# A thought chain's steps set into other places, and its four result rows broadcast through memory

## The chip, the cores and the metric

The kernel runs on one core of a Trainium2 chip. The metric is the time of one execution in device microseconds. The times are a median of runs; the profile is one further execution of the same program, taken by the hardware profiler. The engines are TensorE (PE; its weight loads are PEld), VectorE (DVE), ScalarE (ACT), GpSimd (POOL) and SyncE (SP), which here issues all DMAs.

## What is computed

Four sequences of 1024 rows of 256 go through attention with a window (16 heads of 128, 4 key heads, the newest 64 keys and the first 32), a normalization, a feed-forward block and a normalization. The feed-forward block is where the change lies:

```python
x_norm = layer_norm(x, in_gamma, in_beta)
thought = x_norm[:, -1, :] @ agg_w + agg_b          # 4 rows, one of each sequence
for _ in range(4):
    t = layer_norm(thought, pn_gamma, pn_beta)
    t = gelu(t @ d1_w + d1_b)                        # 256 -> 1024
    thought = thought + (t @ d2_w + d2_b)            # 1024 -> 256
broadcast = (thought @ bc_w + bc_b)[:, None, :]      # one row for a whole sequence
gate = sigmoid(x @ gate_w + gate_b)
out = layer_norm(x + gate * broadcast, out_gamma, out_beta)
```

The thought chain is a serial chain on four rows, the last ones of the four sequences after attention. Every row of the output needs its result.

## The kernel before

The 4096 rows are cut into eight chunks of 512. Chunks 0 to 3 are the second halves of the four sequences, chunks 4 to 7 the first halves. A chunk is 16 quads; a quad is one of four key groups by one of four blocks of 128 rows. Per quad TensorE makes scores (L472) and transposes the quad before it (L488); VectorE takes row maxima (L625), ScalarE exponentiates (L849) and copies the transposed probabilities (L857), TensorE multiplies by the values (L501), and VectorE transposes and normalizes that (L632 to L636). Projections of queries and keys run ahead (L439, pj): TensorE projects, VectorE rotates (L620, L621), two DMAs swap halves (rope_s<-rope_t), GpSimd adds (L997). In quads 0 and 2 of four there are two projections, in places A and B, in quads 1 and 3 one, in place A.

All that is not attention is cut into named steps, set by hand into places A, B and C of a quad (the dictionaries at the top of the file). Every engine walks through the quads and the places in the same order, does its part of each step there, then its part of that place's projection. TensorE's values step comes after the projection of place A, VectorE's normalization of the quad before after the rotation of place A. GpSimd adds a projection one place later. On ScalarE the copy of the transposed probabilities and the exponentials of a quad stand ahead of all its places.

Most steps of TensorE write one PSUM bank, `misc`. The steps in PE_STEPS are numbered; before step number idx TensorE waits for `misc_read` of idx, which VectorE counts up when it has read the step before.

The steps:
- OT0, OT1: transposes of the attention output; ScalarE makes e_hi, VectorE e_lo (L697). OP0, OP1: output projection, VectorE adds y (L702). BN0, BN1: statistics on VectorE, root on GpSimd. NM0, NM1: normalization on ScalarE (L872) to x1. X1T0, X1T1, G0, G1: transposes of x1, the gate's projection, z on VectorE (L716), tanh on ScalarE. These belong to the chunk before the one in whose quads they stand.
- XT0, XT1, XTE: transposes of the next chunk's input; ScalarE makes x_hi (L894, L896), VectorE x_lo (L694). V0, V1: its values; ScalarE copies v_low (L887), VectorE adds (L681, L683).
- Chunk 4 ("thought") carries the chain. TX: input normalization of the four rows (L656 to L663), with GpSimd's root (L1010, L1012). TN, TT, TU: TensorE transposes the four rows (L552), VectorE copies t_t (L759). TA: the first product (L555). TH: first layer (L559), VectorE adds the bias to hid (L767), ScalarE applies Gelu (L919), for which it loads another table, and loads the exponential's again after it. TD: VectorE transposes hid (L670), TensorE makes the second layer (L565), VectorE copies its four quarters (L769). TS: TensorE folds the quarters (L567), VectorE adds them to the thought (L772) and normalizes it for the next step (th_norm, which waits for the root on GpSimd in its middle). TB0, TB1: the broadcast, as products of 128 equal rows (L572); VectorE reads them to bc_sb (L782).
- FA to FE: the last part of a finished chunk; FA0 and FA1 read bc_sb first. They begin in chunk 5.

tail_rows (L334, L335) loads the four rows. SP waits for a step's semaphore inside its one queue, so what stands behind waits too.

## Time and profile before

| | us |
|---|---|
| median of 3 runs | 734.03 |
| lowest and highest | 727.71, 734.75 |
| the profiled execution | 730.49 |
| its span, first to last instruction | 728.6 |

Busy shares of the span: PE 86%, PEld 69%, DVE 75%, ACT 53%, POOL 48%. The mean granted clock of TensorE is 0.947 of the full one. The profile's times count from the first instruction. An instruction's idle time is the gap before it on its engine, with what ended it. Matmul records overlap, as they are pipelined.

### The profile page before, as it was taken

The numbers are of one execution on the slowest core, as the hardware profiler recorded it, in microseconds if no ns is written. First come the engines' busy times: TensorE is split into PE (matmuls) and PEld (weight loads), VectorE is DVE, ScalarE is ACT, GpSimd is POOL, SyncE is SP. The second block draws the span as 40 slices with busy tenths as digits, with TensorE's granted clock in tenths as the row PEclk, the third lists the DMA queues.
The fourth block names the chain that finished last, engine by engine and source line by source line (L and its number), as shares of the span: only waits on it lengthen the run. The fifth ranks groups of instructions, "written<-read, shape, count | busy, mean of one in ns | idle before, by whom it ended". The sixth has DMA issues, their size and how long they took to land.

```text
span 728.6 us, 14152 instructions
## 1 busy us (share of the span) xinstructions
PE 623.6 (86%) x4728; PEld 505.8 (69%) x4760; DVE 550.0 (75%) x1368; ACT 389.0 (53%) x972; POOL 346.1 (48%) x476
## 2 busy tenths in 40 slices
PE   5777999989999999999977899898998899886661
PEld 4655788878888888777755567786677687675451
DVE  5465778877887788768866676979897879888745
ACT  2235555655566556655635563665666655646732
POOL 1235345433443344324423223857676657857653
PEclk9788999999999999999999999999999989999865
DMA  6554566655544554455333253335743346434001
GB/s 182 138 140 123 145 153 147 163 154 153 129 117 108 132 127 106 112 158 133 90 85 74 64 127 74 80 95 129 157 117 82 99 99 145 103 87 131 30 14 43
DMA packets 76196, 82.78 MB, mean 114 GB/s; under 512 B 29911, under 2 KB 48986, under 8 KB 76126
## 3 DMA queue, kind: packets, MB, share of 16 engines
q1 hardware_dynamic: 76126, 81.90, 45.6%
q8 instruction: 38, 0.62, 0.3%
q14 instruction: 32, 0.26, 0.1%
HBM read 23.92 MB, written 7.61 MB: 43 GB/s over the span
## 4 chain that ended last, share of the span: by engine, by line
PE 46%; DVE 24%; DMA 10%; ACT 6%; issue 6%; POOL 3%; SPq 3%; another core or an unknown queue 0%; DVEq 0%; ACTq 0%; POOLq 0%
PE pj L439 18%; DMA rope_s<-rope_t 10%; PE s_ps L472 8%; DVE rope_t L620 5%; DVE rope_c L621 5%; PE misc L439 5%; PE pt_ps L488 4%; PE pv_ps L501 3%; DVE neg_max L625 2%; ACT d_w L872 2%; POOL q_sb L997 2%; DVE fstats L641 2%; SPq L297 2%; ACT prob L849 2%; PE misc L547 2%
## 5 line engine op out<-in xcount | busy, mean ns | idle before, releaser
L997 POOL TENSOR_TENSOR q_sb<-rope_c,rope_s 128x512 f32<-128x512 f32 x128 | 164.0, 1282 | 200.8 <-DMA rope_s<-rope_t 151.3
L849 ACT ACTIVATE prob<-s_ps,neg_max 128x128 f32<-128x128 f32 x512 | 146.2, 371 | 79.3 <-DVE neg_max L625 78.8
L620 DVE TENSOR_TENSOR rope_t<-pj,rope_sb 128x512 f32<-128x512 f32 (+1 forms) x192 | 117.8, 614 | 82.9 <-PE pj L439 51.3
L439 PE MATMUL pj<-x_hi,w_hi 128*128 128x512 f32 (+2 forms) x384 | 159.3, 415 | 13.6 <-DVE x_lo L694 5.6
L472 PE MATMUL s_ps<-k_sb,q_sb 128*128 128x128 f32 x1024 | 143.3, 285 | 2.6 <-issue 2.0
L857 ACT COPY prob_t<-pt_ps 128x512 f32<-128x512 f32 x128 | 75.0, 586 | 129.1 <-PE pt_ps L488 128.8
L439 PE MATMUL pj<-x_lo,w_hi 128*128 128x512 f32 (+2 forms) x384 | 142.6, 371 | 0.0
L439 PE MATMUL pj<-x_hi,w_lo 128*128 128x512 f32 (+2 forms) x384 | 142.1, 370 | 0.0
L472 PEld LDWEIGHTS s_ps<-k_sb,q_sb 128*128 128x128 f32 x1024 | 131.8, 198 | 9.8 <-issue 5.9
L621 DVE TENSOR_TENSOR rope_c<-pj,rope_sb 128x512 f32<-128x512 f32 (+1 forms) x192 | 116.7, 608 | 0.0
L439 PEld LDWEIGHTS pj<-x_hi,w_hi 128*128 128x128 f32 x384 | 74.9, 195 | 35.4 <-issue 12.5
L625 DVE TENSOR_REDUCE neg_max<-s_ps 128x4 f32<-128x512 f32 x128 | 87.0, 680 | 8.2 <-remote 4.2
L488 PE MATMUL pt_ps<-id_f,prob 128*128 128x128 f32 x512 | 79.7, 279 | 7.7 <-ACT prob L849 6.0
L439 PEld LDWEIGHTS pj<-x_hi,w_lo 128*128 128x128 f32 x384 | 74.6, 194 | 11.4
L439 PEld LDWEIGHTS pj<-x_lo,w_hi 128*128 128x128 f32 x384 | 75.2, 196 | 5.7
L501 PE MATMUL pv_ps<-prob_t,v_sb 128*17 128x128 f32 x1024 | 54.0, 283 | 26.8 <-ACT prob_t L857 21.7
L488 PEld LDWEIGHTS pt_ps<-id_f,prob 128*128 128x128 f32 x512 | 61.9, 144 | 12.9 <-ACT prob L849 9.1
L997 POOL TENSOR_TENSOR k_line<-rope_c,rope_s 128x256 f32<-128x256 f32 x64 | 51.3, 802 | 34.2 <-DMA rope_s<-rope_t 30.4
L501 PEld LDWEIGHTS pv_ps<-prob_t,v_sb 128*17 128x17 f32 x1024 | 17.2, 95 | 68.3 <-issue 37.0
L636 DVE TENSOR_TENSOR o_sb<-o_turn,rcp 128x64 f32<-128x64 f32 x128 | 55.4, 433 | 4.4
L868 ACT COPY k_sb<-k_line 128x768 f32<-128x768 f32 x64 | 54.7, 855 | 0.0
L439 PE MATMUL misc<-og_hi,e_hi 128*128 128x256 f32 x128 | 41.1, 321 | 14.1 <-DVE e_lo L697 14.1
(132 smaller groups left out, 863.7 us busy)
## 6 DMA issues: line engine op xcount, KB each, us to landing
rope_s<-rope_t SPq DMA_DIRECT2D x384, 128.0 KB, 2.3
v_sb<-v_dram SPq DMA_DIRECT2D x32, 136.0 KB, 3.2
x_in<-x_steps SPq DMA_DIRECT2D x16, 256.0 KB, 3.1
y<-x_steps SPq DMA_DIRECT2D x16, 256.0 KB, 3.0
out<-d_w SPq DMA_DIRECT2D x16, 256.0 KB, 2.5
d_w<-d_t SPq DMA_DIRECT2D x8, 256.0 KB
x_dram<-x SPq DMA_DIRECT2D x8, 256.0 KB, 2.5
big<-x_dram SPq DMA_DIRECT2D x8, 256.0 KB, 4.5
```

What stands on the lines that cost most here:

```text
L439: last = mm(o, w(a, k), x(b, k), start=(k == 0 and n == 0), stop=(k == KT - 1 and n == 2))
L472: mm(bank[:, u * KEYS:(u + 1) * KEYS], q_sb[:, stage % 2, b, :, :].rearrange("p h n -> p (h n)"), k_sb[:, b, :, :].rearrange("p s n -> p ( ...
L488: last = nc.tensor.transpose(pt_ps[quad % 2][:, u * P:(u + 1) * P], prob[:, quad % 2, u, :], id_f[:])
L501: last = mm(pv_ps[u * BLK:u * BLK + VW, 0:P], v_sb[:, it % 2, 4 * m + u, g * VW:(g + 1) * VW], prob_t[:, quad % 2, u * P:(u + 1) * P], sta ...
L620: v.tensor_tensor(rope_t[:, job % TB, 0:n], bank[:, 0:n], rope_sb[:, 1, lo:hi], ALU.mult)
L621: v.tensor_tensor(rope_c[:, job % RB, 0:n], bank[:, 0:n], rope_sb[:, 0, lo:hi], ALU.mult).then_inc(rope_mul, 1)
L625: v.tensor_reduce(out=neg_max[:, quad % 4, :], in_=s_ps[quad % 2][:, :].rearrange("p (u n) -> p u n", u=QUADS), axis=AX.X, op=ALU.max, neg ...
L636: v.tensor_tensor(o_sb[:, m, g * REP * DV:(g + 1) * REP * DV].rearrange("p (h d) -> p h d", d=DV), turned[:, :, 0:DV], rcp[:, quad % 2, :, ...
L849: last = sc.activation(prob[:, quad % 2, u, :], s_ps[quad % 2][:, u * KEYS:(u + 1) * KEYS], ACT.Exp, bias=neg_max[:, quad % 4, u:u + 1], s ...
L857: sc.copy(prob_t[:, quad % 2, :], pt_ps[quad % 2][:, :]).then_inc(pt_ready, 1)
L868: sc.copy(k_sb[:, half, 1:, :].rearrange("p b s n -> p b (s n)"), band).then_inc(k_ready, 1)
L997: gp.tensor_tensor(dst, c, s, ALU.add).then_inc(rope_add, 1)
```

## The change

The steps of chunk 4 get other places. The epilogue of chunk 3 is drawn together (OT1 to quad 0, OP1 to quad 1, G1 to quad 5). XT0, XT1 and XTE of the next chunk go from quads 8 and 9 to quads 2 and 3, V0 and V1 from quads 10 and 11, place C, to quads 9 and 11, place A. The chain starts one quad earlier, and each of its four rounds takes another pair of places: TT and TH stand in B and C of an even quad, TD and TS in B and C of the odd quad behind it. th_norm is cut: its last instruction becomes a step of its own, TM, one place or more behind, so that it and not th_norm waits for GpSimd's root. TB0 and TB1, 16 matmul records that write 128 equal rows for each sequence, become one TB, which writes four rows; VectorE scales them and adds the bias into tn, SP stores tn to a DRAM buffer and loads it from there to all partitions, row 0 by itself and rows 1 to 3 with a second DMA. FA waits for these loads. tail_rows is issued one place earlier.

```diff
@@ -50,16 +50,18 @@
             (4, "C"): ["NM1"], (5, "C"): ["G0"], (6, "B"): ["X1T1"], (7, "B"): ["G1"]}
-EPILOGUE_THOUGHT = {(0, "B"): ["OP0"], (1, "A"): ["BN0"], (1, "B"): ["OT1"], (2, "A"): ["OP1", "NM0"], (2, "B"): ["BN1"],
-                    (3, "A"): ["NM1"], (3, "C"): ["X1T0"], (4, "B"): ["G0"], (4, "C"): ["X1T1"], (5, "C"): ["G1"]}
+EPILOGUE_THOUGHT = {(0, "B"): ["OP0"], (0, "C"): ["OT1"], (1, "A"): ["BN0"], (1, "B"): ["OP1"], (2, "A"): ["NM0", "BN1"],
+                    (2, "C"): ["NM1"], (3, "B"): ["X1T0"], (4, "A"): ["G0"], (4, "B"): ["X1T1"], (5, "A"): ["G1"]}
 PREPARE = {(8, "A"): ["XT0"], (8, "C"): ["XT1"], (9, "C"): ["XTE"], (10, "C"): ["V0"], (11, "C"): ["V1"]}
+PREPARE_THOUGHT = {(2, "A"): ["XT0"], (2, "B"): ["XT1"], (3, "A"): ["XTE"], (9, "A"): ["V0"], (11, "A"): ["V1"]}
 OWN = {(15, "C"): ["OT0"]}
 
-THOUGHT = [("TX", 0, (5, "A")), ("TN", 0, (5, "C")), ("TA", 0, (6, "B"))]
+THOUGHT = [("TX", 0, (4, "A")), ("TM", 0, (4, "B")), ("TN", 0, (4, "C")), ("TA", 0, (5, "B")), ("TM", 1, (6, "A"))]
 for n in range(STEPS):
-    THOUGHT += [("TT", n, (7 + 2 * n, "A")), ("TH", n, (7 + 2 * n, "B")), ("TD", n, (8 + 2 * n, "A")), ("TS", n, (8 + 2 * n, "B"))]
-THOUGHT += [("TU", 0, (15, "A")), ("TB0", 0, (15, "B")), ("TB1", 0, (15, "C"))]
+    THOUGHT += [("TT", n, (6 + 2 * n, "B")), ("TH", n, (6 + 2 * n, "C")), ("TD", n, (7 + 2 * n, "B")), ("TS", n, (7 + 2 * n, "C"))]
+    THOUGHT += [("TM", n + 2, (8 + 2 * n, "A"))] if n < STEPS - 1 else []
+THOUGHT += [("TU", 0, (14, "A")), ("TB", 0, (14, "B"))]
 
@@ -70,7 +72,7 @@
 
-PE_STEPS = {"OT0", "OT1", "V0", "V1", "OP0", "OP1", "X1T0", "X1T1", "G0", "G1", "XT0", "XT1", "XTE", "TN", "TA", "TT", "TH", "TD", "TS", "TU", "TB0", "TB1"}
+PE_STEPS = {"OT0", "OT1", "V0", "V1", "OP0", "OP1", "X1T0", "X1T1", "G0", "G1", "XT0", "XT1", "XTE", "TN", "TA", "TT", "TH", "TD", "TS", "TU", "TB"}
 V_LOADS = [(13, "B"), (14, "A"), (14, "C"), (15, "B")]
@@ -100,7 +102,7 @@
     if kind != "last":
-        for at, names in PREPARE.items():
+        for at, names in (PREPARE_THOUGHT if kind == "thought" else PREPARE).items():
             add(at, names, it + 1)
@@ -148,7 +150,6 @@
 INDEX = {(name, arg): idx for steps in STEP.values() for name, arg, idx in steps}
-THOUGHT_OVER = INDEX["TB1", 0] + 1
 
@@ -163,6 +164,7 @@
         v_dram = nc.dram_tensor("v_dram", (NCH, XW, VROW), f32, kind="Internal").ap()
+        bc_dram = nc.dram_tensor("bc_dram", (BATCH, D), f32, kind="Internal").ap()
         x1_dram = nc.dram_tensor("x1_dram", (NSTORE, CHUNK, D), f32, kind="Internal").ap()
@@ -246,6 +248,7 @@
         th_rows, th_mv, th_ve, th_rstd, hid_turned = sem("th_rows"), sem("th_mv"), sem("th_ve"), sem("th_rstd"), sem("hid_turned")
+        bc_rows, bc_stored, bc_first, bc_rest = sem("bc_rows"), sem("bc_stored"), sem("bc_first"), sem("bc_rest")
         th_link, gelu_ready = sem("th_link"), sem("gelu_ready")
@@ -390,8 +393,15 @@
                             sp.dma_start(*later[q]).then_inc(ffn_loaded, 16)
-                        if kind == "thought" and at == (3, "B"):
+                        if kind == "thought" and at == (3, "A"):
                             tail_rows()
+                        if kind == "thought" and at == (14, "C"):
+                            sp.wait_ge(bc_rows, 1)
+                            sp.dma_start(bc_dram, tn).then_inc(bc_stored, 16)
+                        if kind == "thought" and at == (15, "C"):
+                            sp.wait_ge(bc_stored, 16)
+                            sp.dma_start(bc_sb[:, 0, :], bc_dram[0:1, :].broadcast_to([P, D])).then_inc(bc_first, 16)
+                            sp.dma_start(bc_sb[:, 1:, :], bc_dram[None, 1:, :].broadcast_to([P, BATCH - 1, D])).then_inc(bc_rest, 16)
                         if kind in ("store", "thought") and at == (4, "B"):
@@ -566,10 +576,8 @@
                 else:
-                    for b in range(2):
-                        for k in range(KT):
-                            row = t_t[:, k, 2 * int(name[2]) + b:2 * int(name[2]) + b + 1].broadcast_to([P, P])
-                            last = mm(misc[:, b * D:(b + 1) * D], row, bc_w[:, k, :], start=(k == 0), stop=(k == KT - 1))
+                    for k in range(KT):
+                        last = mm(misc[0:BATCH, 0:D], t_t[:, k, :], bc_w[:, k, :], start=(k == 0), stop=(k == KT - 1))
                 last.then_inc(misc_done, 1)
@@ -652,15 +660,12 @@
 
-            def th_norm(rows, gamma, beta, n):
+            def th_norm(rows, gamma, n):
                 v.bn_stats(tst[:], rows).then_inc(th_link, 1)
                 v.scalar_tensor_tensor(out=tn, in0=rows, scalar=tmv[:, 0:1], in1=gamma, op0=ALU.subtract, op1=ALU.mult).then_inc(th_link, 1)
-                chain()
-                dve.wait_ge(th_rstd, n + 1)
-                v.scalar_tensor_tensor(out=tn, in0=tn, scalar=trs[:, 1:2], in1=beta, op0=ALU.mult, op1=ALU.add).then_inc(th_rows, 1)
 
@@ -728,7 +733,9 @@
                     dve.wait_ge(tanh_ready, n * 2 + (a + 1 if src == "E" else 2))
-                    dve.wait_ge(misc_read, THOUGHT_OVER)
+                    dve.wait_ge(bc_first, 16)
+                    if (src, n) != ("S", 0):
+                        dve.wait_ge(bc_rest, 16)
                     v.scalar_tensor_tensor(out=f1[:, tiles, :], in0=ts[:, tiles, :], scalar=1.0, in1=b.broadcast_to([P, 2, D]), op0=ALU.add, op1=ALU.mult).then_inc(f_gated, 1)
@@ -754,7 +761,11 @@
                     dve.wait_ge(tail_x, 32)
-                    th_norm(last_x, in_gamma, in_beta, 0)
+                    th_norm(last_x, in_gamma, 0)
+                elif name == "TM":
+                    chain()
+                    dve.wait_ge(th_rstd, n + 1)
+                    v.scalar_tensor_tensor(out=tn, in0=tn, scalar=trs[:, 1:2], in1=in_beta if n == 0 else pn_beta, op0=ALU.mult, op1=ALU.add).then_inc(th_rows, 1)
                 elif name in ("TN", "TT", "TU"):
@@ -762,7 +773,7 @@
                     dve.wait_ge(misc_read, idx + 1)
-                    th_norm(th, pn_gamma, pn_beta, 1)
+                    th_norm(th, pn_gamma, 1)
                 elif name == "TH":
@@ -773,14 +784,14 @@
                         dve.wait_ge(misc_read, idx + 1)
-                        th_norm(th, pn_gamma, pn_beta, n + 2)
+                        th_norm(th, pn_gamma, n + 2)
                     else:
                 else:
-                    a = int(name[2])
-                    v.scalar_tensor_tensor(out=bc_sb[:, 2 * a:2 * a + 2, :], in0=misc[:, :].rearrange("p (b d) -> p b d", b=2), scalar=0.5,
-                                           in1=bc_b[:, None, :].broadcast_to([P, 2, D]), op0=ALU.mult, op1=ALU.add).then_inc(misc_read, 1)
+                    v.scalar_tensor_tensor(out=tn, in0=rows, scalar=0.5, in1=bc_b[0:BATCH, :], op0=ALU.mult, op1=ALU.add).then_inc(misc_read, 1)
+                    dve.wait_ge(misc_read, idx + 1)
+                    v.memset(carry[:], 0.0).then_inc(bc_rows, 1)
 ```

## Rows read from the trace of the kernel before

**Rows 1.** Busy time by stretch: start:end and length, busy us (instructions), clock, DMA.

```profile
262.40:337.30 74.90, 71.75 (x571) 59.34 (x575) 58.86 (x139) 42.14 (x111) 29.92 (x36) 1.00 0.52 128
337.30:446.50 109.20, 92.05 (x738) 69.54 (x741) 75.34 (x191) 54.45 (x123) 36.20 (x48) 0.97 0.38 89
```

**Rows 2.** Waits of TensorE from 337.3 to 446.5: total, times, longest.

```profile
PE misc L552 <- DVE z L716: 4.3, 1, 4.3
PE misc L565 <- DVE bc_sb L670: 2.7, 4, 0.8
...
PE misc L439 <- DVE e_lo L697: 1.1, 1, 1.1
```

**Rows 3.** Timeline of TensorE, end of quad 15: start, length, instruction, idle time before.

```profile
441.33 1.99 PE L572 MATMUL misc<-bc_w,t_t 128*128 128x256 f32 x8 [0.78 <-DVE bc_sb L782]
444.11 0.66 PE L547 MATMUL misc<-id_f,o_sb 128*128 128x128 f32 x4 [0.79 <-DVE bc_sb L782]
```

**Rows 4.** Timeline of quad 9, TensorE and VectorE, from its projection on.

```profile
395.33 0.50 PE L439 MATMUL pj<-x_hi,w_hi 128*128 128x512 f32 x1
...
396.94 0.41 PE L501 MATMUL pv_ps<-prob_t,v_sb 128*17 128x128 f32 x8
397.04 0.69 DVE L620 TENSOR_TENSOR rope_t<-pj,rope_sb 128x512 f32<-128x512 f32 x1 [0.98 <-PE pj L439]
...
398.94 0.42 DVE L767 TENSOR_TENSOR bc_sb<-misc,v 128x256 f32<-128x256 f32 x1
...
399.42 0.38 PE L526 MATMUL misc<-id_f,x_in 96*128 96x96 f32 x2 [1.21 <-DVE bc_sb L767]
```

**Rows 5.** Timeline of quad 10, TensorE's transposes and ScalarE.

```profile
400.67 0.60 PE L488 MATMUL pt_ps<-id_f,prob 128*128 128x128 f32 x4
...
401.30 0.58 ACT L857 COPY prob_t<-pt_ps 128x512 f32<-128x512 f32 x1 [1.15 <-PE pt_ps L488]
...
401.91 1.28 ACT L849 ACT_TABLE_LOAD   x1
...
403.20 1.14 ACT L849 ACTIVATE prob<-s_ps,neg_max 128x128 f32<-128x128 f32 x4
```

**Rows 6.** Timeline of quad 8, behind TD.

```profile
386.21 0.42 DVE L769 COPY bc_sb<-misc 128x256 f32<-128x256 f32 x1 [1.26 <-PE misc L565]
...
386.69 0.66 PE L530 MATMUL misc<-id_f,x_in 128*128 128x128 f32 x4 [0.54 <-DVE bc_sb L769]
```

**Rows 7.** Groups by line, 337.3 to 446.5: busy us, mean ns, idle before.

```profile
L872 ACT ACTIVATE x<-y,rstd 128x256 f32<-128x256 f32 x4 | 2.2, 612 | 0.0
...
L694 DVE TENSOR_TENSOR x_lo<-misc,x_hi 128x512 fp32r<-128x512 f32 (+1 forms) x3 | 1.7, 573 | 2.3 <-ACT x_hi L896 1.4 <-ACT x_hi L894 0.9
...
L896 ACT CAST x_hi<-misc 128x512 fp32r<-128x512 f32 x2 | 1.2, 586 | 2.8 <-PE misc L530 2.8
```

**Rows 8.** Busy time by stretch, of V0 alone (wv_sb) and G1 (e_hi).

```profile
405.90:407.40 1.50, 1.38 (x12) 1.31 (x12) 0.00 (x0) 0.00 (x0) 1.00 0.76 175
...
365.10:367.00 1.90, 1.56 (x8) 1.21 (x8) 0.00 (x0) 0.00 (x0) 1.00 0.14 30
```

**Rows 9.** Busy time by stretch, for the clock (third value from the end).

```profile
371.00:374.30 3.30, 3.18 (x16) 3.10 (x16) 0.78 (x3) 0.63 (x1) 1.09 (x1) 0.50 0.59 161
411.90:415.30 3.40, 1.84 (x24) 1.36 (x13) 1.92 (x6) 1.20 (x3) 0.86 (x1) 1.00 0.48 118
415.40:418.70 3.30, 2.71 (x18) 2.01 (x21) 1.39 (x4) 0.87 (x2) 1.26 (x1) 0.50 0.19 65
...
471.00:477.90 6.90, 4.52 (x40) 3.77 (x39) 5.57 (x11) 4.88 (x12) 4.03 (x5) 1.00 0.49 114
552.00:558.90 6.90, 4.51 (x27) 3.54 (x26) 4.48 (x9) 4.58 (x12) 4.04 (x5) 0.75 0.49 114
```

**Rows 10.** DMA issues: KB each, median us from issue to landing.

```profile
rope_s<-rope_t SPq DMA_DIRECT2D x384, 128.0 KB, 2.3
...
v_dram<-v_ext SPq DMA_DIRECT2D x8, 25.5 KB, 1.9
```

## The prediction

> **What bounds the kernel now.** I began with the busy time by stretch [rows 1]. The fifth of eight chunks, which also carries the thought chain, lasts 109.2 us; the chunk before it lasts 74.9. TensorE is busy 92.05 and 71.75 us of them, so the thought chunk costs 34 us more: 20 are work, 14 are waits. Almost all matmul steps outside attention share one PSUM bank, so TensorE, which runs in order, must wait at each such step until VectorE has read the step before. VectorE is in order too. The price of a moved step is therefore what VectorE, ScalarE and GpSimd have queued ahead of the read that releases TensorE. The view of waits [rows 2] and the timelines [rows 3 to 6] give these prices. I count from OP0 of quad 0 to the first scores of the next chunk, and take a wait of TensorE from the end of its last matmul.
>
> **What goes.** (a) TB0 and TB1: the second starts at 441.33 and OT0 after it at 444.11, 2.78 us with the wait between, and each half has the same work and a wait of 0.78 or 0.79 [rows 3]: 5.55 us. The new TB is 4 of the 16 records, so 1.0 us, and its bank was read a projection and a values step earlier: no wait at it nor at OT0. Gain 4.55; bounds 3.75 (one wait stays) and 5.05 (four columns of weights halve it).
> (b) OP1's wait of 1.1 for OT1's e_lo [rows 2] goes, because OT1 now stands before the scores of quad 1 and OP1 after them. Gain 1.1, or 0 if e_lo is as late there.
> (c) TN waits 4.3 now [rows 2]: TX's normalization waits for GpSimd's root, and G1's z, which TN follows on the bank, stands behind it on VectorE. After, TN follows X1T1 and TM0 in quad 4. From G0's start VectorE must wait for G0 (1.6, [rows 8]), then get through z (0.7), TX (1.4: an estimate, four short instructions at up to 0.42, the nearest row being L767), a rotation with normalize (1.9, [rows 4]), X1T1's e_lo (0.7) and TM0 (0.5): about 7 us. TensorE needs 1.6 for G0, 1.6 for each of two projections, 0.4 for values and 0.5 for X1T1, so 5.7 less overlap, about 5.4. A wait of 1.6 stays; gain 2.7, bounds 1.5 and 4.3.
> The root one place later saves VectorE its idle time; where TensorE paid for that, it is in (c) and in the next sum.
>
> **What comes.** All other waits of the chunk are now 17.15 (span less busy, [rows 1]) less 4.3, 1.1 and the 1.6 of (a), so 10.1. I build what replaces them from the new places:
> - *TD in place B of an odd quad.* VectorE transposes the hidden layer only after that quad's rotation and normalize. Today a hid addition stands just so: values at 396.94, rotation from 397.04, hid from 398.94 to 399.36, TensorE released at 399.42 [rows 4], 2.48 after the values step began. With a transposition I take 2.55, less 0.41 of values: a wait of 2.15. Today TD stands in place A of an even quad and waits 0.7 (2.7 in all, [rows 2]). Two quads (7 and 13) are plain: 4.3.
> - *V0 and V1 in quads 9 and 11, ahead of such a TD.* v_low comes on ScalarE behind that quad's exps, and these behind the table load after Gelu: transposes at 400.67, a copy, a load of 1.28, exps until 404.34 [rows 5], 3.67 later. With 0.3 for v_low (half the x_hi copy, [rows 7]) and 0.45 for VectorE's addition (nearest row x_lo, 0.57) the rotation starts 4.4 after the transposes; by TensorE alone (transposes 0.36, V0 1.3 [rows 8], projection 1.6 [rows 4]) it would start after 3.2. Hence 1.2 more: 3.3 and 3.3, together 6.6.
> - *TS right behind TD*: the copy of the quarters is in between, 0.54 [rows 6], four times: 2.2. Today a projection covers it at three of four.
> - *XT0, XT1, XTE in quads 2 and 3.* XT0's x_hi stands on ScalarE behind the transposes and the copy (1.2), exps (1.15) and NM0 (1.1, two of L872); then come x_hi 0.59 and x_lo 0.7 [rows 5, 7]. XT1 is released 4.9 after quad 2's transposes; TensorE gets there after 2.4. Wait 2.5. XTE's x_hi is behind exps of quad 3, a wait of 0.8 at X1T0, and 0.5 follows at G0. Together 3.8.
> - *TT and TH.* TT0 waits 0.9 for TM1 (behind TA's statistics and the row maximum); each TH waits 0.45 for the copy of t_t behind rotation and normalize: 2.7 in all.
>
> Sum 4.3 + 6.6 + 2.2 + 3.8 + 2.7 = 19.6, or 9.5 more than the 10.1 it replaces. Bounds: 17.3 if the V quads cost what plain ones do, 22 if the small terms are half as large again. With (a) to (c), 8.35, this is +1.15 without the clock.
>
> **Clock.** Two stretches of this chunk have TensorE at the lower level (1.2 GHz, clock 0.50): 371.0 to 374.3, after the 4.3 wait, and 415.4 to 418.7, after a stretch with 1.84 us of work in 3.4 [rows 9]. At the full level half of their work time would have done: 3.18 and 2.71 us, so 1.6 and 1.35 lost, 2.95. After the change the long waits are 2.5 (quad 2), 1.6 (TN), 2.15 with 0.54 (quads 7, 13) and 3.3 with 0.54 (9, 11). Two stretches of other chunks with equal work, 4.52 and 4.51 us in 6.9, went differently: one keeps 1.00 throughout, the other has 0.75 on average [rows 9]. So I take two falls for quads 9 and 11, 0.7 each for 7 and 13, 0.6 for quad 2 and 0.2 for TN: 4.2 at 1.45 are 6.1, which is 3.15 more. Bounds: 2 falls and 6.
> The Trainium skill ("TensorE: Matmul & The Clock Gate", section "Why this matters for your kernels") has the clock drop back only after idle gaps that are longer than the plain waits here; by it the two V quads alone would fall. The 415.4 row speaks against that, as no wait near it is that long. By the rule the sum would be that of the first rival.
>
> **Edits costed at nothing.** The store of four rows and the two broadcast loads: today TB1 starts at 441.33 [rows 3], TB now stands a quad ahead of that, and FA0 follows in place C of the next chunk's quad 0 (446.5 on, [rows 1]), so over 8 us. A store lands in 1.9 and 128 KB in 2.3 [rows 10], the other 384 KB in at most three times that, and they are not needed until quad 8. On SP, the store's wait stands before the swap of quad 15, but VectorE makes that swap's data after TB; the load's wait is a quad behind the store. The next chunk's first swap queues behind 512 KB, up to 6.9 us, and the rotation that needs it is two projections later, about as long. If that cover is gone, 2 us. tail_rows, one place earlier, waits for NM1 ahead of quad 3's swap, whose rotation comes later than NM1 by my working: 0, else 1. FA's waits on the loads replace one on the bank: 0.
>
> **Sum.** -4.55 - 1.1 - 2.7 + 9.5 + 3.15 = +4.3. The profiled execution took 730.49 (span 728.6), so 734.8. The three runs shown have a median of 734.03, 3.5 above it; all four executions have a mean of 731.7, 1.3 above it. I add 1.3 and say **736**.
>
> **Rivals.**
> 1. *The clock falls only after the longest waits* (two falls, 2.9, against 2.95 now): +1.1, time 733. For it: one of two equal stretches left the clock alone. Against it: the other one, and the stretch before 415.4.
> 2. *Six falls at 1.6, waits as computed*: 9.6 - 2.95 + 1.15 = +7.8, time 739 to 740. For it: TD's wait is followed by a second one at once.
> 3. *Faster: TD's wait isn't there.* If VectorE has the hidden layer transposed when TensorE comes to TD, as it nearly has today (0.7), then 10.9 becomes 2.8, and 3.4 of the 4.2 falls go with it (4.9): 4.3 - 8.1 - 4.9 = -8.7, time 723. It decides in quad 7, where TD must start within 1 us of the values step's end. Against it: VectorE's order is fixed in the code, and the rotation ahead needs the same quad's projection.
> 4. *The table load delays more than it shows.* In the rows a copy ends at 401.88, the load at 403.19, and exps start at 403.20 [rows 5]: nothing is added to 1.28. If a delay of the load's own size met both V quads: +2.6, time 739. The Trainium skill ("ScalarE: Activation LUTs", section "What ACT_TABLE_LOAD costs") has a drain of 1.38 us added to every switch. The trace shows none.
>
> **How the numbers follow.** Forecast 0.50, its own range 731 to 741; rivals 0.20, 0.15, 0.12 and 0.03. About 1% (7.3 us) is what a measurement of this kernel can tell from no change. The forecast gives 0.37 within that and 0.13 slower (its waits and falls at their upper bounds); rival 1 is within it; rival 2 is slower in 0.12 of 0.15, rival 4 in 0.03; rival 3 is faster. So faster 0.12, same 0.60, slower 0.28. The range 728 to 744 leaves out rival 3 and the far end of rival 2.
>
> **What would show it.** Right: the thought chunk takes 110 to 117 us; TD in quads 7 and 13 waits about 2.1 and in 9 and 11 about 3.3, each for the transposition; XT1 waits 2.5 for x_lo; TN's wait is under 2; TB's matmuls are 1 us and OT0 does not wait; the chunk has three to five stretches at 0.50. Wrong: TD's waits under 1, fewer than three low stretches, or a wait of FA0 for the broadcast.

## The result, and the profile after

Twenty runs of each kernel: the kernel before has a median of 731.79 us (726.65 to 737.99), the changed one 736.87 us (731.37 to 743.12). The ratio is 1.0068, with an interval of 1.004 to 1.0097: slower by 0.7%, some 5 us. Ratios and mean clocks, here and below, leave out the slow runs, those more than 1.5% above the fastest of the same kernel.

Page of the changed kernel: busy time with its share and instructions by engine, and the granted clock in 40 slices.

```profile
PE 625.8 (85%) x4716; PEld 505.0 (69%) x4748; DVE 549.5 (75%) x1368; ACT 388.2 (53%) x972; POOL 345.9 (47%) x476
...
PEclk9899999998999999999999889999999999999765
```

I compare the stretch on which the prediction was built: from OP0 of quad 0 of the thought chunk to the first scores of the next chunk. Before it goes from 338.3 to 444.6, after from 340.8 to 452.1. Busy time by stretch (start:end and length, then busy us with instructions of PE, PEld, DVE, ACT, POOL; clock; DMA share; GB/s), the kernel before first:

```profile
338.30:444.60 106.30, 89.20 (x716) 67.39 (x716) 73.81 (x187) 53.47 (x121) 36.05 (x48) 0.97 0.38 89
```

```profile
340.80:452.10 111.30, 91.40 (x705) 67.18 (x705) 71.57 (x184) 52.71 (x121) 33.44 (x46) 0.91 0.33 81
355.20:358.60 3.40, 3.40 (x17) 3.33 (x16) 2.24 (x7) 2.59 (x5) 0.43 (x2) 0.51 0.33 77
372.30:375.70 3.40, 3.40 (x19) 3.34 (x18) 0.81 (x3) 1.63 (x5) 1.65 (x2) 0.50 0.46 119
406.40:413.30 6.90, 5.86 (x32) 3.49 (x33) 2.97 (x8) 0.00 (x0) 2.04 (x3) 0.51 0.16 38
423.50:430.30 6.80, 4.91 (x26) 2.58 (x28) 3.03 (x10) 0.00 (x0) 2.03 (x3) 0.50 0.28 77
```

The stretch is 5.0 us longer, although TensorE has 11 records fewer in it: its busy time is up by 2.2, since 20.5 us of the stretch run at 1.2 GHz (clock 0.50) where 6.8 did before [rows 9]. Outside the stretch it is 2.5 us more ahead of it (chunk 1, whose code is the same, has a low stretch from 164.1 to 170.9) and 3.6 less behind it.

Waits of TensorE in that stretch after the change (total, times, longest), which answer to [rows 2]:

```profile
PE misc L575 <- DVE bc_sb L675: 11.5, 4, 3.6
PE misc L562 <- DVE bc_sb L768: 2.7, 2, 1.9
PE misc L540 <- DVE x_lo L699: 2.4, 1, 2.4
PE misc L577 <- DVE bc_sb L780: 2.2, 4, 0.5
PE misc L557 <- DVE x_lo L699: 0.5, 1, 0.5
PE misc L449 <- DVE e_lo L702: 0.3, 1, 0.3
```

TD (L575) waits for its transposition (L675) in all four rounds: 2.18, 3.46, 3.63 and 2.18. XT1 (L540) waits 2.4, TN 1.9, the four TS (L577) 0.54 each. The 4.3 for z and the 1.1 of OP1 for e_lo [rows 2] are gone. All waits together (the stretch less TensorE's busy time) are 19.9 us, against 17.1 before. The first TD, in quad 7, runs at the full level:

```profile
390.32 1.05 PE L575 MATMUL misc<-d_w,bc_sb 128*4 128x256 f32 x16 [2.18 <-DVE bc_sb L675]
```

Timeline of quad 9 after, which answers to [rows 4, 5] (start, length, instruction, idle time before):

```profile
400.52 0.59 ACT L868 COPY prob_t<-pt_ps 128x512 f32<-128x512 f32 x1 [0.47 <-PE pt_ps L498]
401.12 1.28 ACT L860 ACT_TABLE_LOAD   x1
402.42 1.14 ACT L860 ACTIVATE prob<-s_ps,neg_max 128x128 f32<-128x128 f32 x4
403.43 0.33 ACT L898 COPY v_low<-misc 128x192 f32<-128x192 f32 x1
403.85 0.22 DVE L686 TENSOR_TENSOR v_ext<-misc,v_low 96x64 f32<-96x64 f32 x1 [3.08 <-ACT v_low L898]
...
406.31 0.44 DVE L675 STREAM_TRANSPOSE bc_sb<-bc_sb 128x256 f32<-128x256 f32 x1
406.90 1.89 PE L575 MATMUL misc<-d_w,bc_sb 128*4 128x256 f32 x16 [3.46 <-DVE bc_sb L675]
408.85 0.42 DVE L780 COPY bc_sb<-misc 128x256 f32<-128x256 f32 x1 [2.10 <-PE misc L575]
409.33 1.02 PE L577 MATMUL misc<-bc_sb,fold 128*4 128x256 f32 x2 [0.54 <-DVE bc_sb L780]
```

The chain runs as forecast: copy, table load, exponentials, v_low, VectorE's addition (VectorE idle for 3.08 us ahead of it), rotation, and only then TD's transposition. TD's 16 records then take 1.89 us, because the clock fell at 406.4, still within the wait; in quad 7 they took 1.05.

The broadcast, timeline of TensorE, which answers to [rows 3]:

```profile
446.39 1.03 PE L580 MATMUL misc<-bc_w,t_t 128*4 128x256 f32 x4
...
451.59 0.66 PE L557 MATMUL misc<-id_f,o_sb 128*128 128x128 f32 x4
```

Neither TB nor OT0 (L557) waits, and FA0 shows no wait for the loads from memory: the first was issued at 455.23 and took 3.2 us, FA0 begins at 459.77.

### The profile page after: what moved, and what is told of

Same layout as the page of the kernel before. It is cut to its first block, busy times and chain, and to the rows that moved or that the text cites. A ratio compares the mean times of both kernels' runs of the same rounds, so it can differ in the third digit from the quotient of the medians.

```text
span 732.5 us, 14131 instructions
## 1 busy us (share of the span) xinstructions
PE 625.8 (85%) x4716; PEld 505.0 (69%) x4748; DVE 549.5 (75%) x1368; ACT 388.2 (53%) x972; POOL 345.9 (47%) x476
## 4 chain that ended last, share of the span: by engine, by line
PE 19%; DVE 18%; ACT 5%; issue 4%; DMA 2%; POOL 1%; SPq 1%; ACTq 0%; DVEq 0%; POOLq 0%
PE pj L449 6%; PE s_ps L482 4%; DVE rope_t L628 3%; DVE rope_c L629 3%; PE misc L449 3%; DMA rope_s<-rope_t 2%; PE pt_ps L498 2%; DVE fstats L649 2%; ACT d_w L883 2%; DVE neg_max L633 2%; ACT prob L860 1%; PE pv_ps L511 1%; DVE o_turn L640 1%; DVE e_lo L702 1%; DVE o_sb L644 1%
## 5 line engine op out<-in xcount | busy, mean ns | idle before, releaser
L860 ACT ACTIVATE prob<-s_ps,neg_max 128x128 f32<-128x128 f32 x512 | 146.3, 371 | 74.4 <-DVE neg_max L633 73.8
L449 PE MATMUL pj<-x_hi,w_hi 128*128 128x512 f32 (+2 forms) x384 | 158.6, 413 | 15.1 <-DVE x_lo L699 5.6
L868 ACT COPY prob_t<-pt_ps 128x512 f32<-128x512 f32 x128 | 75.1, 586 | 154.8 <-PE pt_ps L498 154.7
L482 PE MATMUL s_ps<-k_sb,q_sb 128*128 128x128 f32 x1024 | 146.8, 289 | 2.7 <-issue 2.4
L482 PEld LDWEIGHTS s_ps<-k_sb,q_sb 128*128 128x128 f32 x1024 | 134.3, 201 | 13.8 <-issue 9.7
L449 PE MATMUL pj<-x_hi,w_lo 128*128 128x512 f32 (+2 forms) x384 | 142.1, 370 | 0.0
L449 PE MATMUL pj<-x_lo,w_hi 128*128 128x512 f32 (+2 forms) x384 | 142.0, 370 | 0.0
L449 PEld LDWEIGHTS pj<-x_hi,w_hi 128*128 128x128 f32 x384 | 74.7, 195 | 33.7 <-issue 8.6
L498 PE MATMUL pt_ps<-id_f,prob 128*128 128x128 f32 x512 | 80.9, 282 | 7.4 <-ACT prob L860 5.7
L449 PEld LDWEIGHTS pj<-x_hi,w_lo 128*128 128x128 f32 x384 | 74.1, 193 | 11.3
L449 PEld LDWEIGHTS pj<-x_lo,w_hi 128*128 128x128 f32 x384 | 74.8, 195 | 5.8
L498 PEld LDWEIGHTS pt_ps<-id_f,prob 128*128 128x128 f32 x512 | 63.2, 146 | 12.6 <-ACT prob L860 8.6
L449 PE MATMUL misc<-og_hi,e_hi 128*128 128x256 f32 x128 | 41.2, 322 | 12.8 <-DVE e_lo L702 12.8
## 6 DMA issues: line engine op xcount, KB each, us to landing
rope_s<-rope_t SPq DMA_DIRECT2D x384, 128.0 KB, 2.3
```

The lines of the kernel that those rows point to most:

```text
L449: last = mm(o, w(a, k), x(b, k), start=(k == 0 and n == 0), stop=(k == KT - 1 and n == 2))
L482: mm(bank[:, u * KEYS:(u + 1) * KEYS], q_sb[:, stage % 2, b, :, :].rearrange("p h n -> p (h n)"), k_sb[:, b, :, :].rearrange("p s n -> p ( ...
L498: last = nc.tensor.transpose(pt_ps[quad % 2][:, u * P:(u + 1) * P], prob[:, quad % 2, u, :], id_f[:])
L860: last = sc.activation(prob[:, quad % 2, u, :], s_ps[quad % 2][:, u * KEYS:(u + 1) * KEYS], ACT.Exp, bias=neg_max[:, quad % 4, u:u + 1], s ...
L868: sc.copy(prob_t[:, quad % 2, :], pt_ps[quad % 2][:, :]).then_inc(pt_ready, 1)
```

## Experiments

The recorded theory (W where the expectations use letters): the steps' new places set the waits, by what VectorE has queued ahead of each read, and the longer waits drop TensorE's clock. Rivals: the chain's own serial length sets the end, so that a wait removed at one step comes back at the next (D); or the clock alone makes the difference, whatever the places. A table of what the runs gave; stretch, waits (TensorE's idle time) and low time (clock 0.50) are those between OP0 and the next chunk's first scores, in each run's profile. The last columns have the median of all runs, that of the kernel before in the same session, and the ratio.

| kernel | stretch | waits | at 0.50 | median | before then | ratio (interval) |
|---|---|---|---|---|---|---|
| before | 106.3 | 17.1 | 6.8 | 731.79 | | |
| changed | 111.3 | 19.9 | 20.5 | 736.87 | 731.79 | 1.0068 (1.004 to 1.0097) |
| v_late | 111.9 | 18.2 | 23.9 | 736.53 | 730.95 | 1.0074 (1.0035 to 1.0112) |
| rounds_earlier | 109.8 | 17.7 | 20.5 | 730.83 | 730.95 | 0.9983 (0.9948 to 1.0019) |
| fill_td | 111.3 | 16.2 | 13.6 | 732.99 | 730.95 | 1.0055 (1.002 to 1.009) |
| fill_all | 108.2 | 12.7 | 6.8 | 732.2 | 730.95 | 1.0036 (0.9999 to 1.0074) |
| fill_fit | 103.4 | 8.2 | 0 | 729.43 | 733.64 | 0.9989 (0.9949 to 1.0029) |
| before_fill | 104.1 | 11.2 | 3.4 | 729.57 | 733.14 | 0.9947 (0.9909 to 0.9985) |
| tb_undone | 113.2 | 19.8 | 17.1 | 742.12 | 733.64 | 1.0104 (1.0046 to 1.0162) |
| td_earlier | 99.0 | 13.1 | 3.4 | 727.4 | 733.64 | 0.992 (0.9884 to 0.9956) |
| best | 96.4 | 10.6 | 3.4 | 722.57 | 733.64 | 0.9853 (0.9806 to 0.99) |

The fill kernels add matmuls whose result nothing reads. The low stretches differ from run to run, so a median moves by less, or more, than the stretch of one profile does.

The mean granted clock of the timed runs shows what they have on average: 0.949 for the kernel before (63 runs), 0.938 for the changed one (18), 0.951 for fill_fit (12) and 0.948 for td_earlier (10). With the two levels 1.00 and 0.50 that is some 74, 91, 71 and 76 us of an execution at the lower one (an estimate: twice the missing share, times the span). Among runs of one kernel, a microsecond more of it goes with 0.4 us more time in the kernel before and 0.3 in the changed one. So the 17 us more of the changed kernel are worth 5 to 7 us (an estimate from these), as much as the whole difference, and fill_fit has 20 us less of it than the changed kernel, as in its profile. In the profiles of fill_all and before_fill more of it lies outside the stretch (83.6 and 90.3 us, 71.0 in the kernel before), so nothing here rests on their whole length.

**The values away from TD (v_late).**

```diff
-(9, "A"): ["V0"], (11, "A"): ["V1"]}
+(9, "C"): ["V0"], (11, "C"): ["V1"]}
```

> Edit: of the changed kernel, V0 and V1 alone go from place A to place C of quads 9 and 11, behind TS. The path meant below runs from OP0 of quad 0 of the thought chunk to the first scores of the next chunk: 106.3 us in the kernel before, 111.3 in the changed one. Theory W (waits and clock): v_low no longer stands behind exps ahead of TD, so TD's waits in quads 9 and 11 fall from 3.46 and 3.63 to the plain 2.2; V0 and V1 pay 0.5 each for TS's read; and as the plain waits of quads 7 and 13 left the clock at its upper level, the two low stretches of 6.9 us behind quads 9 and 11 go, with about 2.7 us each. Path 104 to 105, time about 5 to 7 us below the changed kernel's 736.9. Rival C (only the clock costs, the longer wait is covered elsewhere): path 106. Rival M (the wait moves along with V0 and V1): path 110 to 112.

Waits of TensorE, and three of its low stretches:

```profile
PE misc L575 <- DVE bc_sb L675: 8.7, 4, 2.2
...
PE misc L527 <- DVE bc_sb L783: 1.0, 2, 0.5
```

```profile
405.70:412.50 6.80, 6.30 (x29) 5.69 (x28) 3.04 (x9) 0.54 (x2) 2.00 (x3) 0.50 0.00 0
422.70:429.50 6.80, 5.70 (x23) 4.74 (x25) 2.82 (x9) 0.27 (x1) 2.04 (x3) 0.50 0.13 39
439.80:443.20 3.40, 2.83 (x19) 0.52 (x19) 0.42 (x1) 0.00 (x0) 2.53 (x2) 0.50 0.83 193
```

All four TDs now wait 2.18. So 2.8 us of the 11.5 belong to the values ahead of TD (1.28 and 1.45 a quad), and 2.18 is the price of the place alone, as worked out. V0 and V1 wait 0.5 each in their new places. But the 104 to 105 us that W expected did not come, and the time is not lower: the clock falls after three of the four plain waits too (quads 9, 11 and 13, not 7), and the low time is 23.9 us. So it is not the longest waits alone that bring it down.

**Rounds a place earlier (rounds_earlier).** With v_late, and all four steps of a round one place earlier:

```diff
-("TT", n, (6 + 2 * n, "B")), ("TH", n, (6 + 2 * n, "C")), ("TD", n, (7 + 2 * n, "B")), ("TS", n, (7 + 2 * n, "C"))
+("TT", n, (6 + 2 * n, "A")), ("TH", n, (6 + 2 * n, "B")), ("TD", n, (7 + 2 * n, "A")), ("TS", n, (7 + 2 * n, "B"))
```

> Edit: V0 and V1 as in v_late, and each round's TT, TH, TD, TS one place earlier: A and B of the even quad, A and B of the odd one. TD then stands ahead of the quad's rotation and normalize. Theory W: four waits of TD fall to 0.8 (as in the kernel before), TS's wait of 0.54 is covered by the projection, TT waits about 0.8 for TM instead, TH waits for nothing; no low stretch from quad 7 on. Path 97 to 99, which is 12 to 14 us less than the changed kernel and 7 to 9 less than the kernel before: time about 722 to 725. Rival C (only the clock costs): path about 106, as for v_late by C. Rival D (the chain of the four rows is serial and as long as two quads, so that TT waits for what TD no longer waits for): TT waits 2 us or more in each round, path 104 or more.

Waits of TensorE:

```profile
PE misc L562 <- DVE bc_sb L768: 7.1, 5, 2.2
PE misc L575 <- DVE bc_sb L675: 3.6, 4, 1.0
PE misc L527 <- DVE bc_sb L783: 3.3, 2, 1.6
```

TD's wait falls from 11.5 to 3.6, but TT (L562) now stands too soon for TM (L768), and V0 and V1 (L527) for the end of the round: the wait moves from TD to its neighbours, and the sum is 17.7. The rival of the serial chain is right in part: TT waits 1.85, 2.17, 0.79 and 0.40, at 2 us in one round and not in each, and the stretch is no shorter than the kernel before's. The median is that of the kernel before, though this profile's stretch is 3.5 us longer: its clock is the lowest of its runs (0.937, their mean is 0.947), so the 20.5 us at the lower level are more than they have on average.

**Work in the wait (fill_td, fill_all, fill_fit).** If the clock costs the time, small matmuls in the waits should give it back with the places unchanged. fill_td has 24 ahead of TD in quads 9 and 11; fill_all has also 16 ahead of XT1 and 13 ahead of TN; fill_fit has fills at XT1 (16), TN (12) and all four TDs (13, 24, 24, 13). In fill_td they stand behind the wait on the bank, ahead of that for the transposition; in fill_fit ahead of both, as here for two of the TDs:

```diff
+                if name == "TD" and arg in (1, 2):
+                    for _ in range(24):
+                        mm(s_ps[0][:, 0:256], id_bf[:], edge_sb[:, 0:256], start=True, stop=True)
...
                 if misc is misc_bank and idx > 0:
                     pe.wait_ge(misc_read, idx)
```

> Edit: the changed kernel, with 24 small matmuls of 256 columns (bf16, into a bank that the next scores overwrite) put in ahead of TD in quads 9 and 11, about 2.6 us that fit into its waits of 3.5. Nothing that is computed changes. Theory W: TD starts as late after the values step as before (3.5), but the clock stays at 1.00, so the two low stretches of 6.9 us go and with them 2.7 us each: path 105.5 to 106.5, time about 5 us below the changed kernel. Rival S (the low clock is only a sign of the wait, the matmuls in it would have waited for VectorE anyway): path 110.5 to 111.5, no difference.

fill_td: quads 9 and 10 take 15.6 us together instead of 18.1, quads 11 and 12 16.6 instead of 18.7, with no low stretch in them. But the clock fell at three places that had kept it in the changed kernel's profile (381.0 after TT0, 391.2 after quad 7's TD, 439.0 after quad 13's), while TN's wait of 1.94 brought no fall this time. The stretch is as long as without the fill, which alone would speak for S: the 4.6 us won in four quads were spent in others.

TT0 waited 2.38 here, 0.72 in the changed kernel. VectorE and GpSimd ahead of it, fill_td's timeline:

```profile
378.13 1.27 POOL L1011 TENSOR_TENSOR q_sb<-rope_c,rope_s 128x512 f32<-128x512 f32 x1
378.17 1.50 DVE L771 SCALAR_TENSOR_TENSOR bc_sb<-bc_sb,trs,v 4x256 f32<-4x256 f32 x1
...
379.82 0.26 PE L562 MATMUL misc<-id_f,bc_sb 4*128 4x4 f32 x2 [2.38 <-DVE bc_sb L771]
```

TM (L771) takes 1.50 us, while GpSimd adds; see the last section.

> Edit: as fill_td, and 16 and 13 more of these matmuls ahead of XT1 in quad 2 and of TN in quad 4, inside their waits of 2.4 and 1.9. Theory W: no low stretch is left in the chunk; the two behind quads 2 and 4 cost about 1.5 us each, so path 102.5 to 104, which is 2.5 to 4 us less than the kernel before although all longer waits are still there: time about 728 to 730. Rival S: path 110.5 to 111.5. Rival X (the stretch of 355 in the changed kernel is hidden by XTE's wait for ScalarE): path 104 to 105.

fill_all: the fills at XT1 and TN keep the clock at these places as well; two low stretches are left (390.3 and 438.1), after the two plain TDs without a fill. The stretch is 108.2, where W expected 102.5 to 104.

> Edit: the changed kernel with small matmuls ahead of the bank's wait (not behind it, as in fill_td) at XT1 (16), TN (12) and all four TD (13, 24, 24, 13), each within the wait that stands there. Path as defined for v_late. Theory W: every step starts when it did at the upper clock, no low stretch in the chunk; the path is the changed kernel's 111.3 less what its 20.5 us of low clock cost, about 8: 103 to 104, some 2.5 us less than the kernel before, about 729. Rival S (the low clock costs nothing by itself): 110 to 111.5. Rival F (filling delays steps as much as the clock did): 108 or more, as fill_all's 108.2 with 6.8 us still low.

Busy time by stretch and timeline of quad 9 in fill_fit:

```profile
336.40:439.80 103.40, 95.23 (x809) 70.92 (x807) 71.29 (x184) 52.91 (x121) 33.86 (x46) 1.00 0.37 87
```

```profile
395.98 2.79 PE L520 MATMUL s_ps<-edge_sb,id_bf 128*128 128x256 bf16 x24
399.51 1.05 PE L587 MATMUL misc<-d_w,bc_sb 128*4 128x256 f32 x16 [0.74 <-DVE bc_sb L687]
```

With work in every long wait the clock stays at 1.00 through the stretch, which takes 103.4 instead of 111.3, as W expected: by these two profiles 7.9 us is what the low clock costs the changed kernel. Half of the work in its four low stretches, 17.6 us, would be 8.8 (an estimate). TD starts no earlier against its values step than it did; what is saved is the doubled work behind the waits (TD 1.05 instead of 1.89).

**The same for the kernel before (before_fill).** 36 matmuls ahead of TN, where it waits 4.3, and 12 ahead of V1.

```diff
+                if name == "TN":
+                    for _ in range(36):
+                        mm(s_ps[0][:, 0:256], id_bf[:], edge_sb[:, 0:256], start=True, stop=True)
+                if name == "V1" and arg == 5:
+                    for _ in range(12):
+                        mm(s_ps[0][:, 0:256], id_bf[:], edge_sb[:, 0:256], start=True, stop=True)
```

> Edit: the kernel before, with 36 small matmuls ahead of TN's wait of 4.3 and 12 ahead of V1's of 1.6 (256 columns, bf16, into a bank that the next scores overwrite). Theory W: its two low stretches go and with them the 2.95 of the prediction; path 103 to 104, the same as fill_fit's 103.45, so that without the clock the change's gains and losses cancel. Rival U (the kernel before loses more or less to the clock than its two stretches show): path under 102 or over 105, and the change is then not neutral without the clock.

Busy time by stretch:

```profile
340.30:444.40 104.10, 92.91 (x764) 70.02 (x764) 73.56 (x187) 53.48 (x121) 35.87 (x48) 0.98 0.38 92
397.40:400.80 3.40, 2.85 (x28) 1.18 (x27) 2.34 (x6) 1.69 (x2) 1.27 (x1) 0.50 0.20 46
```

Both old low stretches are gone, but one has come at a new place, 397.4. Half of its 2.85 us of work is 1.4, so without it about 102.7 (an estimate). By the fills the kernel before pays 3.6 for the clock and the changed one 7.9; without the clock the two stand at 102.7 and 103.4. With half of the work in the low stretches taken off instead, they stand at 103.4 and 102.5. They are nearly equal, and which of them is ahead is not shown.

**The broadcast taken back (tb_undone).** TB0 and TB1 in places 14B and 14C, no way through memory:

```diff
-THOUGHT += [("TU", 0, (14, "A")), ("TB", 0, (14, "B"))]
+THOUGHT += [("TU", 0, (14, "A")), ("TB0", 0, (14, "B")), ("TB1", 0, (14, "C"))]
```

> Edit: the changed kernel with the broadcast undone: TB0 and TB1 with their 16 records in places B and C of quad 14, read by VectorE to all partitions, no store and no loads. Theory W: two blocks of 2.0 us and a wait of 0.8 for each read that nothing covers, against 1.0 now: 3.5 to 4.6 us more in quads 14 and 15, path about 115, time about 741. Rival L (the loads of the broadcast slow the next chunk by as much): quads 14 and 15 as in W, but the next chunk's first four quads 2 us or more faster. Rival P (VectorE was what quads 14 and 15 waited for): less than 2 us.

Timeline of TensorE at its end:

```profile
442.25 1.99 PE L576 MATMUL misc<-bc_w,t_t 128*128 128x256 f32 x8
445.03 1.99 PE L576 MATMUL misc<-bc_w,t_t 128*128 128x256 f32 x8
...
446.86 1.05 PE L476 MATMUL s_ps<-k_sb,q_sb 128*128 128x128 f32 x8
```

Quads 14 and 15 take 13.6 us together, 8.8 in the changed kernel. Not all of that is the broadcast: here a low stretch reaches 4.7 us into quad 14, all of it work, so 2.3 of the 4.9 is the clock. From the values step to the scores of quad 15 it is 441.91 to 446.86, 4.95 us; with TB it is 446.16 to 448.33, 2.17. The new broadcast saves 2.8 against these places, less than expected, because a projection between the two products and scores behind the second cover the waits that they have in their old places [rows 3]. The low stretches at XT1 and TN did not come in this execution, so the whole stretch is only 2 us longer. Rival L is out: the first four quads of the next chunk take 18.9 us with the loads, 19.0 here and in the kernel before.

**TD and TS a place earlier (td_earlier).** rounds_earlier moved TT too, and TT had no room. Here only TD and TS move, to A and B of the odd quad; V0 and V1 go to the quad ahead:

```diff
-(9, "A"): ["V0"], (11, "A"): ["V1"]}
+(8, "A"): ["V0"], (10, "A"): ["V1"]}
-("TD", n, (7 + 2 * n, "B")), ("TS", n, (7 + 2 * n, "C"))
+("TD", n, (7 + 2 * n, "A")), ("TS", n, (7 + 2 * n, "B"))
```

> Edit: of the changed kernel only TD and TS one place earlier (A and B of the odd quad, TT and TH stay in B and C of the even one), and V0, V1 into place A of quads 8 and 10, where no TD follows and no table load stands ahead of exps. Theory W: TD waits 0.8 four times instead of 2.2 to 3.6, TS 0, TT less than in rounds_earlier (under 0.5), so waits fall by about 10, and no low stretch comes behind quads 7 to 13; those behind XT1 and TN stay. Path 95 to 98, 8 to 11 us less than the kernel before, time about 721 to 724. Rival D (the serial chain of the four rows sets the pace, as TT's waits of 1.9 and 2.2 in rounds_earlier suggest): new waits of 1.5 us or more at TH or TD, path 102 or more, time at the kernel before's.

Its waits and its stretch:

```profile
PE misc L575 <- DVE bc_sb L675: 3.2, 4, 0.8
PE misc L562 <- DVE bc_sb L768: 3.1, 3, 2.0
PE misc L540 <- DVE x_lo L699: 2.4, 1, 2.4
PE misc L562 <- DVE v_lin L688: 1.7, 2, 1.2
```

```profile
337.40:436.30 98.90, 85.78 (x707) 63.44 (x704) 71.54 (x184) 53.11 (x121) 34.10 (x46) 0.98 0.37 91
```

TD waits 0.79 in all four rounds; TS, a projection behind it, doesn't wait; one low stretch is left. The stretch is 12.3 us shorter than the changed kernel's and the median 727.4, 0.8% under the kernel before. That is nearer to W than to the serial rival (102 or more), but past W's bounds of 95 to 98 and 721 to 724: the waits fall by 6.8 and not by 10, as TT, in the place that it had, now waits up to 1.2 for V1's addition (L688). So the other moves had a gain, and the place of TD took it away. V0 and V1 have other places here than in rounds_earlier, so how much of the gap between the two runs is theirs and how much TT's is not shown.

**A version faster than both (best).** td_earlier, with the chain's steps ahead of the epilogue's where both stand in one place (VectorE does TX before z and TM0 before e_lo), and NM0 one place later, out of the way of XT0's x_hi on ScalarE:

```diff
-(2, "A"): ["NM0", "BN1"],
+(2, "A"): ["BN1"], (2, "B"): ["NM0"],
...
+        if kind == "thought":
+            for name, n, at in THOUGHT:
+                add(at, [name], n)
         for at, names in (EPILOGUE_THOUGHT if kind == "thought" else EPILOGUE).items():
             add(at, names, it - 1)
-    if kind == "thought":
-        for name, n, at in THOUGHT:
-            add(at, [name], n)
```

> Edit: td_earlier, and the thought's steps ahead of the epilogue's where they share a place (TX ahead of G0's z, TM0 ahead of X1T1's e_lo on VectorE), and NM0 one place later, so that XT0's x_hi is not behind it on ScalarE. Theory W: TN's wait falls from 1.9 to about 0.5 and XT1's from 2.4 to 1.3, so both stretches of low clock in quads 2 to 5 go: 2.5 of waits and 3 of clock less than td_earlier, path 90 to 93, time about 716 to 719. Rival D as there. Rival N (NM0 later makes X1T0 late, the wait moves to quad 3): XT1 1.3, but X1T0 over 1.5, path as td_earlier.

```profile
PE misc L540 <- DVE x_lo L699: 1.4, 1, 1.4
PE misc L562 <- DVE bc_sb L768: 1.4, 2, 0.9
PE misc L562 <- DVE e_lo L702: 0.7, 1, 0.7
```

```profile
339.40:435.80 96.40, 85.85 (x708) 62.60 (x705) 70.51 (x184) 53.35 (x121) 34.25 (x46) 0.98 0.38 94
```

These are its waits of TensorE and its stretch. XT1's wait is 1.4 instead of 2.4, TN's 0.7 instead of 2.0, and the clock does not fall in quads 2 to 5, as expected. The stretch is 96.4, not the expected 90 to 93: TT's and TD's waits are still there, and the clock falls at 404.5, after a wait of 1.23. The median is 722.57, a ratio of 0.9853 to the kernel before (0.9806 to 0.99).

## Why the prediction was right

The direction and the mechanism came out: forecast +4.3 us in the profiled stretch, measured +5.0; forecast 736, measured 736.87. That the sum is so near is in part luck, since two errors offset each other: the waits were put 1.3 us too high and the clock's extra cost 1.2 too low. Step by step:

- *TB.* The record is 1.03 us and neither it nor OT0 waits, so the 5.55 of [rows 3] became 1.03 and 4.5 went, as forecast. tb_undone splits it: 2.8 is work, the other 1.7 the two waits, which another place alone would have saved.
- *OP1's and TN's waits.* OP1's is gone (1.1). TN still waits, 1.94 against 1.6 forecast; in best, where TX stands ahead of z on VectorE and TM0 ahead of e_lo, it falls to 0.7. So the step's reasoning, VectorE's queue ahead of TM0, holds.
- *TD.* 2.15 and 3.3 forecast; 2.18 twice, 3.46 and 3.63. v_late separates the two parts: 2.18 for the place, 1.28 and 1.45 for the values (1.2 forecast).
- *TS, XT, TT and TH.* TS 0.54 four times, exactly. XT1 2.39 against 2.5; X1T0 and G0 0.75 together against 1.3. TT and TH were mis-sized: 2.7 forecast, but TT0 waited 0.72 and no other TT or TH appears in the list of waits. The projection between TT and TH covers the copy of t_t: in quad 6 it ends at 383.57, and TH begins at 383.72. The small terms sum to less than was said, the values to slightly more, and the waits of the stretch are 2.8 above those before, against some 4.1 forecast (19.6 and TN's 1.6, less 17.1).
- *Clock.* Four falls, as forecast, but at other places: after the waits of XT1 and TN and in those of the two V quads, not after the plain TDs. Two of them last twice as long, 6.9 and 6.8 us. The clock costs 7.9 by fill_fit, where 6.1 was forecast, and 3.6 in the kernel before by before_fill, where 2.95 was. This term was mis-sized: +4.3 against +3.15, or +5.8 if half of the work in each low stretch is counted, as the prediction did for the kernel before. Chances by place (0.7, 0.6, 0.2) were the right form, since the same 2.18 wait drops the clock in v_late three times in four and in the changed kernel's profile not at all; a fall's length was the part left out.
- *Without the clock* +1.15 was forecast; 103.4 less 102.7 gives +0.7, and half of the low work -0.9. It is near nothing; the forecast sign is not shown.

The rivals. The first (falls after the longest waits only) is out: the clock fell after 1.94 and 2.39 here, and after 2.18 in v_late. The rule of the Trainium skill ("TensorE: Matmul & The Clock Gate", section "Why this matters for your kernels"), weighed in the prediction, would have had only the V quads fall; the trace disagrees, with falls after those shorter waits. The same page (section "What's actually happening") has the number of slow matmuls at a kernel's start vary between runs of one kernel. No trace here shows that of a start, as there is one of each kernel; what the record has is the mean granted clock of the changed kernel's 18 runs, 0.929 to 0.948. The second rival (six falls, 9.6) was too much for this profile, though the 7.9 lies halfway. The third (TD doesn't wait) was wrong for the change, but its price was real: where TD has a better place the stretch is 12.3 shorter, 13.0 having been worked out (8.1 of waits, 4.9 of falls). The parts are others, 6.8 of waits and 5.6 of TensorE's busy time, and V0, V1 and TS moved as well. The fourth is out: the load takes 1.28 and exponentials follow at 402.42, at once; the drain that the Trainium skill adds ("ScalarE: Activation LUTs", section "What ACT_TABLE_LOAD costs") is not in this trace either.

Settled: why the change is slower than what it replaces; the clock makes the difference, and the waits that set it off are those of the new places. Open: what decides at which of the waits of about 2 us the clock falls, and what lengthens a fall to 6.9 us; no run here varied that by itself.

## What to carry to other kernels

Where one engine runs in order through a shared bank, price a moved step by what the engine that releases the bank has queued ahead of that read; that gave the waits of 1.6 us and more here within 0.4 us, and put the small ones too high. Then ask of every new wait whether it can drop the clock (the shortest that a fall followed here was 1.23 us, in best), and add that cost for the work behind it: the change's waits alone were about paid for by what it removed, and the clock made it slower. When a round of several dependent steps is moved, move the step that waits and look at what it leans on: with TD and TS a place earlier the kernel was 0.8% faster than the one before, with TT and TH moved along it was no faster.

## What the runs showed that was not expected

- *The clock falls after short waits, and is kept by work that nobody reads.* Twenty-four small matmuls (2.79 us) in a wait kept the level at 1.00; with all six waits filled the stretch was 7.9 us shorter. Taking away a fall at one place made falls appear at places that had none (fill_td, before_fill), since what follows starts at another time.
- *VectorE is held up beside GpSimd's addition.* TM's instruction on four rows took 1.50 us while GpSimd added two 128x512 tiles in SBUF (1.27 us, both above), against 0.46 in the other rounds. In rounds_earlier TT's addition (`bc_sb<-bc_sb,v`) took 0.90 at 389.44 beside such an add (388.74 to 390.05), and 0.40 in the changed kernel at 415.75 without one. VectorE's instructions that read PSUM, the rotation and the row maximum, are 0.68 to 0.69 with or without GpSimd beside them in the changed kernel. The Trainium skill ("GPSIMD Engine Reference", section "Specifications") has GpSimd share its SBUF interfaces with VectorE and contend with instructions that have two SBUF inputs; the rows agree, since both that were slowed have two. In these rows it matters which of the two engines begins first. In the eleven traces three of the chain's instructions with two SBUF inputs (`bc_sb<-bc_sb,...`, 4x256) began while such an add ran: they took 1.50, 1.16 and 0.90, and each ended 0.27 or 0.28 us after the add. Fourteen in which the add began later took 0.46 to 0.48, as without it. It was read off, not tested by an experiment of its own.
